# Three places instead of two for high and low weight parts in two chunks of a graph-layer kernel

**Profile.** One profiled execution on the slowest core, in us unless ns is written; L12 is line 12 of the kernel. 1 busy time (PEld: TensorE's weight loads), 2 busy tenths in 40 slices (PEclk: granted clock), 3 DMA queues, 4 the chain that ended last, 5 costly groups with the idle time before them and its releaser, 6 DMA issues.

```text
span 484.3 us, 6518 instructions
## 1 busy us (share of the span) xinstructions
PE 474.1 (98%) x2111; PEld 377.3 (78%) x2117; DVE 348.6 (72%) x495; ACT 247.0 (51%) x389; POOL 84.9 (18%) x155
## 2 busy tenths in 40 slices
PE   7899999999999999999999999999999999999996
PEld 2466667878778888888888888888888888888885
DVE  6998886557768975665667764539988858757684
ACT  4797776776589555531231222116685333354430
POOL 4545520111510220000000000002600200403400
PEclk9999999999999999999999999999999999999999
DMA  8986568998999456555655566737993797998984
GB/s 273 352 313 254 191 213 256 324 319 270 290 317 312 153 200 213 179 180 198 210 194 173 194 209 200 225 133 181 208 255 118 179 260 241 221 264 205 268 204 168
DMA packets 45687, 110.40 MB, mean 228 GB/s; under 512 B 4192, under 2 KB 6240, under 8 KB 45664
## 3 DMA queue, kind: packets, MB, share of 16 engines
q1 hardware_dynamic: 38848, 97.27, 60.7%
q0 software_dynamic: 6528, 12.58, 14.6%
q10 hardware_dynamic: 288, 0.26, 0.2%
HBM read 105.91 MB, written 4.19 MB: 227 GB/s over the span
## 4 chain that ended last, share of the span: by engine, by line
PE 91%; DMA 4%; DVE 3%; ACT 1%; issue 0%; DVEq 0%; ACTq 0%
PE bank L1381 56%; PE bank L1478 31%; DMA stage_t<-in_adj_t 3%; PE bank L1339 3%; PE bank L1328 1%; DMA wgt<-in_weight 1%; PE bank L1352 1%; ACT w_hi L587 1%; DVE w_lo L853 1%; DVE wst L945 1%; DVE bn L787 1%; DVE xq L814 0%; DVE y L806 0%; DVE wgt L982 0%; DVE wgt_q L993 0%
## 5 line engine op out<-in xcount | busy, mean ns | idle before, releaser
L1381 PE MATMUL bank<-moving,w_hi 128*128 (+1 forms) x762 | 257.1, 392 | 1.0 <-DVE w_lo L853 1.0
L1381 PE MATMUL bank<-moving,w_lo 128*128 (+1 forms) x506 | 197.4, 390 | 0.0
L1381 PEld LDWEIGHTS bank<-moving,w_hi 128*128 128x128 f32 x762 | 143.0, 188 | 34.1 <-issue 2.5
L853 DVE TENSOR_TENSOR w_lo<-stage_t,w_hi 128x640 fp32r<-128x640 f32 (+2 forms) x78 | 78.4, 1005 | 84.4 <-ACT w_hi L587 84.1
L587 ACT ACTIVATE w_hi<-stage_t 128x640 fp32r<-128x640 f32 (+2 forms) x78 | 68.8, 882 | 127.0 <-PE bank L1381 121.7
L1381 PEld LDWEIGHTS bank<-moving,w_lo 128*128 128x128 f32 x506 | 95.1, 188 | 18.6
L1478 PE MATMUL bank<-w_hi,moving 128*128 128x512 f32 x304 | 93.6, 389 | 0.0
L1478 PEld LDWEIGHTS bank<-w_hi,moving 128*128 128x128 f32 x304 | 57.0, 188 | 11.9 <-DVE w_lo L927 0.2
L1478 PE MATMUL bank<-w_lo,moving 128*128 128x512 f32 x152 | 59.1, 389 | 0.0
L1478 PE MATMUL bank<-third_hi,moving 128*128 128x512 f32 x144 | 44.3, 389 | 0.0
L493 POOL DMA_DIRECT2D stage_a<-in_adj_t x8 | 10.8, 1356 | 178.5 <-DMA stage_a<-in_adj_t 154.7
(11 more groups left out here) (128 smaller groups left out, 451.2 us busy)
## 6 DMA issues: line engine op xcount, KB each, us to landing
stage_t<-in_adj_t SPq DMA_DIRECT2D x38, 512.0 KB, 3.8
stage_a<-in_adj SPq DMA_DIRECT2D x30, 512.0 KB, 4.8
stage_a<-in_adj_t SPq DMA_DIRECT2D x28, 512.0 KB, 5.6
stage_t<-in_adj_t SPq DMA_DIRECT2D x32, 320.0 KB, 5.2
stage_a<-in_adj SPq DMA_DIRECT2D x16, 448.0 KB, 5.6
stage_t<-in_adj_t SPq DMA_DIRECT2D x16, 384.0 KB, 4.9
stage_a<-in_adj SPq DMA_DIRECT2D x16, 384.0 KB, 5.0
stage_t<-in_adj_t POOLq DMA_DIRECT2D x12, 512.0 KB, 11.6
```

Of the source, the lines that this page charges most:

```text
L853: nc.vector.tensor_tensor(w_lo[:, j % 2, first:cols], from_transpose(c, n, j)[:, first:cols], w_hi[:, j % 2, first:cols].bitcast(F32), ALU ...
L1381: mm = nc.tensor.matmul(bank[:, t % BANKS, :], w[:, i * P:(i + 1) * P], mov, start=(first and m == 0), stop=(last and m == len(passes) - 1))
```

**Starting point.**

- time, median of 3 (lowest, highest): 485.02 us (485.0, 485.13)
- time of the profiled execution: 486.04 us
- its span: 484.3 us
- TensorE matmul busy: 474.1 us, 98% of the span
- TensorE weight load busy: 377.3 us, 78%
- VectorE busy: 348.6 us, 72%
- ScalarE busy: 247.0 us, 51%
- chain that ended last: TensorE 91%, DMA 4%, VectorE 3%, ScalarE 1%
- DMA: 110.40 MB, mean 228 GB/s
- granted TensorE clock: 1.0 of full speed in the whole span

**Reference program.**

```python
# layer 1
h = jnp.maximum(_layernorm(x), 0.0)
support = jnp.matmul(act_quant(h) / act_delta, weight_q / wgt_delta)
support = jax.nn.relu(support * act_delta * wgt_delta)
support_q = act_quant(support)
x = x + jnp.matmul(adj / adj_scaling_factor, support_q / support_delta) * adj_scaling_factor * support_delta
# layer 2
h = jnp.maximum(_layernorm(x), 0.0)
a = (adj + adj.T) * 0.5 + eye
deg = jnp.sum(a, axis=1)
dinv = jnp.where(deg > 0, deg ** (-0.5), 0.0)
x = x + (adj @ (dinv[:, None] * a * dinv[None, :])) @ h
```

**Patch.** In the second and third chunk (numbers 1 and 2), where a slab is only 640 columns wide, the buffers of 2 x 1024 columns are cut into three places of 640 instead of two of 1024. A split there waits for the step three back, and the waits at the borders of the chunks are adapted. ScalarE, VectorE and TensorE have the steps of these chunks written out instead of looped. Chunks 0, 3 and 4 keep their two places, and no buffer grows.

```diff
--- before.py
+++ after.py
@@ -233,6 +233,15 @@
                 return third_hi[:, :], third_lo[:, :]
             return w_hi[:, q % 3, :], w_lo[:, q % 3, :]
 
+        def places(c, k):
+
+
+            if c not in (1, 2):
+                return w_hi[:, k % 2, :], w_lo[:, k % 2, :]
+            width = CHUNKS[c][1] * P
+            at = (0, 2, 1)[(T * (c - 1) + k) % 3] * width
+            return tuple(w[:, :, :].rearrange("p b i -> p (b i)")[:, at:at + width] for w in (w_hi, w_lo))
+
         def pair_of(block, p):
             return (stage_t if block == "a1" else stage_a)[:, p, :]
 
@@ -572,7 +581,15 @@
                 else:
                     act.wait_ge(t_loaded[j], 16 * loads_of(c, n, j))
 
-                if not isinstance(n, int) or n > 0 or j >= 2:
+                if c == 1 and 4 * n + j >= 3:
+                    act.wait_ge(weights_used, T - 1 + 4 * n + j - 2)
+                elif c == 1 and j >= 1:
+                    act.wait_ge(tile_done, tiles_before[1])
+                elif c == 2 and 4 * n + j == 2:
+                    act.wait_ge(tile_done, tiles_before[2])
+                elif c == 2:
+                    act.wait_ge(weights_used, (T - 1) * 2 + 4 * n + j - (1 if 4 * n + j < 2 else 2))
+                elif not isinstance(n, int) or n > 0 or j >= 2:
                     act.wait_ge(weights_used, (T - 1) * c + 4 * n + j - 1)
                 elif c > 0 and j == 0:
                     act.wait_ge(weights_used, (T - 1) * c)
@@ -584,7 +601,8 @@
                     nc.scalar.activation(w_hi[:, j, EDGE:], early_t[0][:, EDGE:], ACT.Copy).then_inc(hi_ready, 1)
                     return
                 sums = {"accum_out": parts[:, c, bass.ds(4 * n + j, 1)]} if LAYER[c] == 1 else {}
-                nc.scalar.activation(w_hi[:, j % 2, :tiles * P], from_transpose(c, n, j)[:, :tiles * P], ACT.Copy,
+                nc.scalar.activation(places(c, 4 * n + j if c in (1, 2) else j)[0][:, :tiles * P],
+                                     from_transpose(c, n, j)[:, :tiles * P], ACT.Copy,
                                      **sums).then_inc(hi_ready, 1)
 
             def sum_rows(c, n, j):
@@ -691,13 +709,9 @@
                     slot0(*ahead(n, j, 3))
             for s in range(11, T):
                 slot0(s // 4, s % 4)
-            for j in range(4):
-                split_hi(1, 0, j)
-                sum_rows(1, 0, j)
-            with act.Fori(1, QT) as n:
-                for j in range(4):
-                    split_hi(1, n, j)
-                    sum_rows(1, n, j)
+            for k in range(T):
+                split_hi(1, k // 4, k % 4)
+                sum_rows(1, k // 4, k % 4)
 
             for j in range(4):
                 split_hi(2, 0, j)
@@ -850,8 +864,9 @@
                                             ALU.subtract).then_inc(lo_first, 1)
                     first = EDGE
                 dve.wait_ge(hi_ready, T * c + 4 * n + j + 1)
-                nc.vector.tensor_tensor(w_lo[:, j % 2, first:cols], from_transpose(c, n, j)[:, first:cols],
-                                        w_hi[:, j % 2, first:cols].bitcast(F32), ALU.subtract).then_inc(lo_ready, 1)
+                hi, lo = places(c, 4 * n + j if c in (1, 2) else j)
+                nc.vector.tensor_tensor(lo[:, first:cols], from_transpose(c, n, j)[:, first:cols],
+                                        hi[:, first:cols].bitcast(F32), ALU.subtract).then_inc(lo_ready, 1)
 
             def symmetrise(c, n, j):
 
@@ -1057,11 +1072,10 @@
                 split_lo(1, 1, j)
                 if j % 2:
                     stats_x1(j // 2, j // 2)
-            with dve.Fori(2, QT) as n:
-                for j in range(4):
-                    split_lo(1, n, j)
-                    if j % 2:
-                        stats_x1(2 * n - 2 + j // 2, j // 2)
+            for k in range(8, T):
+                split_lo(1, k // 4, k % 4)
+                if k % 2:
+                    stats_x1(k // 2 - 2, k // 2 % 2)
 
 
             def degrees(b):
@@ -1366,7 +1380,7 @@
                     pe.wait_ge(q_ready, k + 1)
                 if c == 3:
                     pe.wait_ge(z_ready, k + 1)
-                hi, lo = w_hi[:, parity], w_lo[:, parity]
+                hi, lo = places(c, k if c in (1, 2) else parity)
                 if layer == 1:
                     passes = [(hi, q_all[:, k, :]), (lo, q_all[:, k, :])]
                 else:
@@ -1447,6 +1461,10 @@
                     step(c, 0, 0, first=True, part=(EDGE // P, CHUNKS[c][1]))
                 else:
                     step(c, 0, 0, first=True)
+                if c < 3:
+                    for k in range(1, T):
+                        step(c, k, 0, last=(k == T - 1))
+                    continue
                 step(c, 1, 1)
                 with pe.Fori(1, T // 2 - 1) as m:
                     for j in range(2):
```

**After the run.** The edit hardly moved the run time (-0.15%).

| | before | after |
|---|---|---|
| time, median (lowest, highest) | 485.02 us (484.23, 486.43) | 484.43 us (483.89, 485.18) |
| ratio, 95% interval | | 0.9985 (0.9979 to 0.9991) |
| time of the profiled execution, its span | 486.04 us, 484.3 us | 484.35 us, 482.4 us |

The change is a gain of 0.6 to 0.7 us: 0.59 us between the medians, 0.15% by the ratio, which compares all executions of both kernels and so need not be the ratio of the medians. The two profiled executions are 1.7 us apart (1.9 us by their spans), because that of before was 1.0 us above its own median; the traces exaggerate.

A forecast was written before the change was run, and what follows sets the result against it. The prediction took TensorE to bound the kernel and summed 485.0 - 1.0 (wait) - 0.4 (loops) = 483.6 us, with something perhaps given back at layer 2. It forecast 483.7 us, range 482.9 to 485.2.

The forecast's parts named there:

- TensorE bounds the kernel: From 140.18 to 480.62 us the chain is only TensorE's matmuls, so savings ahead reach the end unless a later input comes late.
- the start of layer 2: Place where something of the saving may be given back, since not all its inputs move; no size given.
- The wait of 1.0 us at step 10 of the third chunk: TensorE idles 1.0 us for a low part; with three places loads come 1 to 2 us earlier, nearly all of it vanishes.
- 0.4 us for steps that are no longer looped: Second term: matmuls of the touched chunks exceed the written-out pace by 0.8 us; half, an estimate, is counted to the loops.
- The excess over 0.2268 us a matmul: Touched chunks' matmuls take 0.229 and 0.231 us against 0.2268 written out, 0.8 us in all; the half not loops: busy memory.
- The sum: 485.0 - 1.0 - 0.4 = 483.6 us; predicted 483.7 us, range 482.9 to 485.2; faster 0.62, same 0.27, slower 0.11.
- 1.4 us that were added up: The two savings in the sum: 1.0 us for the wait and 0.4 us for steps no longer looped.
- The strongest way to slower: Early splits' loads and fetching of unlooped instructions crowd full DMA, giving TensorE two new waits: 486.2 us; slower 0.11.

**Why the prediction was right in direction and twice too large.**

The main cause: with two places for the high and low part and with looped steps, TensorE's weight loads came late at step after step. In the trace of before, 2.04 us pass from the end of a step's last matmul (93.14 us) over split (0.74 us) and low part (0.83 us) to the first weight load of the step after next (95.18 us). The one step in between leaves only 1.91 us, for the load would have to start with the last matmul of that step, at 95.05 us. So the looped steps took up to 2.32 us instead of 2.27. The third place gives this way another step of 2.27 us, and the low part is ready about 2 us early.

That this room is worth the gain is shown where TensorE's steps stay looped: with three places the kernel took 484.59 us (ratio to the kernel before 0.9988, 0.9979 to 0.9997), and with the third place kept and only the old wait put back it took 485.14 us (ratio 1.0003, 0.9994 to 1.0012); each ratio is to the kernel before on the same chip. A low part that takes 0.21 us longer shows the same with all steps written out: two places took 485.68 us (ratio 1.0015) and three 484.48 us (0.9991). How the changed kernel's own gain of 0.6 to 0.7 us (ratio 0.9985, 0.9979 to 0.9991) is shared between its two halves is not shown. Writing out the steps shortens the way too: with two places and all steps written out the same stretch took 1.88 us, the load was just on time and the steps took 2.27 us. That kernel's time, 484.84 us (ratio 0.9995, 0.9987 to 1.0004), is not clear of no change, and its interval overlaps that of the changed kernel.

- *TensorE bounds the kernel, so what is saved in these chunks reaches the end.* Right. After the change the chain is TensorE alone from 74.10 us to 478.73 us, and the start of layer 2 gave nothing back.
- *The wait of 1.0 us at step 10 of the third chunk goes, and with it 1.0 us of the time.* The mechanism was right for the execution that was read: the wait comes from a load behind an early one (in the chain two reloads of that stage buffer follow each other, not one), and after the change only 0.23 us of a held weight load is left there. Its size in the time was wrong. This is the step that failed. The wait was read from one profiled execution of 486.04 us, 1.0 us above the median of 485.02 us, and other executions don't show it: with the third place kept and the old wait put back, the early loads unmoved, TensorE's matmuls had no such wait, and that kernel still took 485.14 us (ratio 1.0003; the profiled execution 485.15 us), the time of the kernel before. When the early loads alone were moved, this wait went too, and the kernel took 485.65 us (ratio 1.0013); what that kernel loses isn't settled. So the wait isn't what the third place earns in most executions.
- *0.4 us for steps that are no longer looped.* Too small for the trace it was read from: the second chunk alone, 16 steps, took 36.67 us before and 36.27 us after, and both chunks together became 2.04 us shorter, of which the wait was 1.0. The cause was only half right. With three places and TensorE looped, looped steps took 2.27 us as well and the time was 484.59 us (ratio 0.9988, 0.9979 to 0.9997). With the steps written out and two places it was 484.84 us (ratio 0.9995, 0.9987 to 1.0004). So a looped step costs only where the low part is late: there the weight load starts 0.14 to 0.16 us behind the end of the low part, and 0.05 to 0.06 us behind it in two steps with TensorE alone written out. How much of the gain writing out alone gives stays open.
- *The excess over 0.2268 us a matmul laid half to busy memory.* No sign of it: after the change the steps took 2.27 us with DMA busier than before (share 1.03 and 398 GB/s from 90 to 100 us, against 0.96 and 322).
- *The sum, 483.7 us, range 482.9 to 485.2, faster the likeliest with 0.62.* The time, 484.43 us, lies in the range, and the interval of the ratio is clear of no change. But the gain, 0.6 to 0.7 us (0.15%), is about half of the 1.4 us that were added up: the wait was counted whole. That the time came as near as it did is in part luck, since the term for the steps, 0.4 us, was too small and its cause half wrong.
- *The strongest way to slower: splits running ahead crowd DMA, and instructions no longer looped must be fetched.* Neither came. The splits did wait more for loads after the change, 5.4 us against 2.5 us from 76 to 155 us, but ahead of time: of TensorE's weight loads only one, at step 10 of the third chunk, was held by 0.23 us. The DMA queues that carry instructions moved 0.30 MB instead of 0.28, a small part of the 110 MB in all.

Both lists are the waits of ScalarE from 76 to 155 us (us in total, times, longest), before and after:

```profile
ACT w_hi L587 <- PE bank L1381: 17.2, 26, 1.3
ACT w_hi L587 <- DMA stage_t<-in_adj_t: 2.5, 2, 1.3
```

```profile
ACT w_hi L604 <- PE bank L1395: 9.8, 13, 1.3
ACT w_hi L604 <- DMA stage_t<-in_adj_t: 5.4, 5, 2.1
```

The waits for TensorE to free a place fell from 17.2 to 9.8 us, those for loads rose from 2.5 to 5.4 us: the splits now run into the loads, not into TensorE.

**What to carry to other kernels.**

Where buffers are taken in turn, add up the way from the release of a place to its next use (here split, low part and the starts between them, 2.04 us) and compare it with the room that the steps in between leave (1.91 us with two places, a step of 2.27 us more with three). Where the two are nearly equal, a further place can pay even if the profile shows no wait of the matmuls; so can a shorter way, and what lengthens it is paid step after step (0.21 us more in the low part made steps of 2.27 us mostly 2.29 to 2.38). The Trainium skill, Perfetto Trace Analysis, section "Optimization Strategy", says that the same gap repeating on the engine that should be saturated can mean too few buffers; here the first weight loads of the looped steps, late by 0.03 to 0.13 us at twelve steps in a row, were that sign, and they were on time with the third place. And a wait that one profiled execution shows once is to be weighed by how far that execution lies from the median, before it is put into a sum.

**What the runs showed of the hardware.**

A weight load that is late by some 0.1 us leaves no gap in TensorE's busy time: it shows 10.00 of 10.00 us with the weight loads at 7.94 us and at 8.29 us alike, and the delay is seen as matmuls that start mostly 0.23 and 0.24 us apart instead of 0.22 and 0.23, and as a late load that overlaps the next one. The way through a hardware loop is slower where an input comes late: with TensorE's steps looped a held weight load started 0.14 to 0.16 us behind the end of its low part, in three kernels, and 0.05 us behind it with the steps written out and the low part in four pieces; with ScalarE's steps looped a split started 0.13 to 0.18 us behind the end of the matmul that freed its place, and 0.10 us with them written out. Splitting a low part of 640 columns into four instructions made it 1.03 us instead of 0.82 us, 0.07 us for each further instruction, less than the 0.1 us that was expected.
